# Attention scores evacuated as half, whole, half over pairs of units; side products at a stage border put at other steps

## The chip, the cores and the metric

One Trainium2 chip, one of its cores. The metric is device time in microseconds (us) of the whole program: the median over several executions, lower is better. PE is TensorE (matmuls), DVE is VectorE, ACT is ScalarE, POOL is GpSimd, SP is SyncE, which issues most DMAs. PSUM, where matmuls write, has 8 banks of 512 float32 numbers per partition.

## What is computed

Four residual layers over `x`, 2048 rows (32 x 64) of 256 features: a linear attention with learned feature maps, a feed-forward layer with weights of three values and 8-bit rows, an 8-bit softmax attention, and four small experts. The change lies in the third layer and where the second goes over into it. Cut to that:

```
# third layer: 16 heads of 16, 2048 queries against 2048 keys
q, k, v = _fq_sym(q * scale), _fq_sym(k), _fq_sym(v, axis=2)   # rounded to 8 bits
attn = einsum('bhqd,bhkd->bhqk', q, k)
attn = softmax(attn, axis=-1)
attn = _fq_unsigned(attn, axis=-1)       # 255 steps of each row's largest
out = einsum('bhqk,bhkd->bhqd', attn, v) @ Wp + bp
# second layer, per row:  x + bit_linear(gelu(bit_linear(rms_norm(layernorm(x)) , w1)), w2)
#   bit_linear rounds its rows to 127 steps of their largest magnitude
# first layer: kv = einsum('bhnf,bhne->bhfe', k_prime, v), the key-value products
```

## The kernel before, in words

**Units.** The third layer is cut into 256 units: 16 query tiles of 128 rows times 16 heads. A unit's scores are 128 x 2048 float32, twice what four PSUM banks leave over for a second copy, so they are made and evacuated in pieces. For unit u:

- PE (`scores`, L1664) makes the first half (1024 keys, two matmuls of 512 columns), later the second half.
- DVE copies each half from PSUM into one of four score buffers and keeps the running maximum in the same instruction: L1911 for the first half (called A(u) here), L1921 for the second, which starts from the first's maximum (B(u)). In the chip's profile each is a TENSOR_SCALAR_CACHE_REDUCE with a short DVE_READ_ACCUMULATOR behind it.
- POOL (L2041) makes the bias of the exponential from the maximum. ACT (L1994) takes exp over all 2048 numbers at once and writes 8-bit integers. SP (L1618) turns them by a DMA transpose. POOL (L2050, "widening") makes bf16 of them, five units behind. PE (L1760) multiplies them with the values, eight units behind, 16 matmuls of 16 columns.

Every engine works through its own list in order; semaphores join them. DVE's order before is A(u), B(u-1), A(u+1), B(u), ...; POOL's is bias(u), widening(u-5). A(u) may not overwrite a score buffer before exp(u-4) is done.

**Loop and border.** The first 32 units are written out one by one ("peeled", `at.first()`), the other 224 are a loop of 32 units run seven times. Into the peeled units the rest of the second layer is woven, for the last two of eight row groups: the functions `rest(k)` of each engine say what is done at unit k. The steps used below, at their places before:

- DVE L1856 to L1867 (k = 8, 9): the normed rows `z`, their gain and scales. ACT L1965, L1968 (k = 8): `z` rounded to integers. SP L1625 (u = 10): `z` turned by DMA. PE L1693 (`hidden`, k = 13 and 14): first products of the feed-forward layer, 8 matmuls of 512 columns. ACT L1974 (k = 10): their GELUs, with a table load before and after.
- DVE L1881 to L1888 (k = 15, 16), ACT L1979, L1982 (k = 14, 15): the same rounding for the hidden rows. SP L1630 (u = 16, 17): hidden rows turned. PE L1686 (`second`, k = 22, 23): second products. DVE L1798 (k = 24): added.
- SP's list interleaves these with the transposes of the units, `turn(u)`, and `turn(u)` itself waits for exp(u) and for widening(u-4).

At the end of each query tile DVE divides and stores a tile's output (L1928, L1931), once in 16 units.

**First layer.** In the last of its peeled steps (`step(l, a, b)` with `l.live and not follows(l)`), PE makes `hidden(a, 0)` and `hidden(a, 1)` (L613) ahead of both key-value products (L590); ACT evacuates in the same order (L763, L742), and then rounds the values (L840).

Of the kernel before, what the change touches and what calls it, by code (L numbers as in the profile page):

```python
# [39 lines left out]
TPG = 2  # L40
# [30 lines left out]
def build(nc, x, ctx_2048, mask_BxS2_ff1, L0_xattn_Wq, L0_xattn_bq, L0_xattn_Wk, L0_xattn_bk, L0_xattn_Wv,  # L71
# [8 lines left out]
    with ExitStack() as whole:  # L80
# [84 lines left out]
        attention_and_experts(nc, block, whole, tensors, bank, both, keep, qT, o_all, x_kept, L1_xattn_Wp, L1_ffn_gate_up_proj,  # L165
# [132 lines left out]
def front(nc, block, whole, tensors, ps, bank, bank16, both, keep, v1T, qT, x_rows, ctx_rows, x_kept, w1, w2, gamma, wq1, bq1, bp):  # L298
# [4 lines left out]
    with ExitStack() as stack:  # L303
# [200 lines left out]
        def _(pe):  # L504
# [134 lines left out]
            def step(l, a, b):  # L639
# [57 lines left out]
                if follows(l):  # L697
                    context_turned(l.n + 1)
                if a.live:
# [31 lines left out]
        def _(act):  # L731
# [52 lines left out]
            def step(l, a, b):  # L784
# [38 lines left out]
                if follows(l):  # L823
                    context_out(l.n + 1)
                if a.live:
                    due(act, hq_made, TPG * a.n)
                    hidden(a, 0)
                if follows(l):
                    keys_out(l.n + 1)
                if a.live:  # L830
                    hidden(a, 1)
                if l.live:
# [656 lines left out]
def attention_and_experts(nc, block, whole, tensors, bank, both, keep, qT, o_all, x_kept, wp, gu, dn, out_rows):  # L1489
# [3 lines left out]
    with ExitStack() as stack:  # L1493
# [12 lines left out]
        SA, SB, O_BANK = (0, 4), 2, 6  # L1506
# [32 lines left out]
        X_BANK, Y_BANK, Z_BANK = 4, 5, 7  # L1539
        SINGLE = BODY  # L1540
# [6 lines left out]
        O_COPY, R_COPY, Z_INT, GELU, H_INT, R_COPY7 = 1, 2, 5, 5, (11, 13), 14  # L1547
        Z_GAIN, Z_SCALE = TPG + 1, TPG + 5
# [6 lines left out]
        def home(at):  # L1555

            return SA[0] if at.first() and at.k < SINGLE else SA[at.k % 2]
# [6 lines left out]
        class At:  # L1564
# [5 lines left out]
            def before(self, lag):  # L1570
                return At(self.i, self.k - lag, self.peeled)

# [13 lines left out]
            def first(self):  # L1586
                return self.peeled and self.i == 0

# [24 lines left out]
        def _(sp):  # L1613
# [46 lines left out]
        def _(pe):  # L1660
            def scores(at, half):
                for n in range(2):
                    c = HALF * half + 512 * n
                    last = pe.matmul(bank((home(at), SB)[half] + n), q_tile[:, at.slot(), at.head() // 2, at.head() % 2, :],  # L1664
                                     keep["kT"][:, at.head() // 2, c:c + 512], start=True, stop=True)
# [31 lines left out]
            def rest(k):  # L1697
# [22 lines left out]
                if k == 14:  # L1720
                    pe.wait_ge(late_copied, GELU + 1)
                    hidden(bank(X_BANK), 1, 1)
# [361 lines left out]
```

## Time and profile before

| | us |
|---|---|
| three timed runs | 1012.72, 1017.8, 1018.9 (median 1017.8) |
| the profiled execution | 1015.25, its span 1013.5 |
| DVE / PE / ACT / POOL busy | 876.7 / 731.9 / 723.4 / 651.3 |

The span is what lies between the first and the last instruction of the profiled execution; its time has 1.75 us more around it. A group's row in the profile gives busy time, the mean of one instruction, and the idle time just ahead of it with what ended that. Timeline rows are: start, duration, engine, line, operation, output<-input with shapes, count, and in brackets the idle time before and the releaser. An instruction's duration can overlap with the next one's start, so a pace is read from start to start.

### The profile page before, as it was taken

How to read it: one execution, taken by the hardware profiler on the slowest of the kernel's cores; microseconds unless marked ns; L12 is line 12 of the kernel's file. 1: busy time of each engine (PE TensorE's matmuls, PEld its weight loads, DVE VectorE, ACT ScalarE, POOL GpSimd, SP SyncE). 2: the span in 40 equal slices, each digit the busy share in tenths (PEclk: the TensorE clock that was granted, in tenths of full speed). 3: DMA queues.
4: the chain of work that ended last, by engine and by line, in shares of the span. 5: the costliest groups of instructions: out<-in, count | busy, mean ns of one | idle time of the engine just before them, and what ended most of it. 6: DMA issues, size and time to landing. Idle time of an engine off the chain costs nothing.

```text
span 1013.5 us, 22150 instructions
## 1 busy us (share of the span) xinstructions
PE 731.9 (72%) x7484; PEld 454.9 (45%) x7573; DVE 876.7 (87%) x1633; ACT 723.4 (71%) x783; POOL 651.3 (64%) x637
## 2 busy tenths in 40 slices
PE   6888888987665667576666666666666766767898
PEld 5667677776422333233233323333333333325797
DVE  1868888889797899899999999999999999996433
ACT  3474555553776867889899899889899889896220
POOL 3323233333154778789889889889889889898200
PEclk9999999997776777778999889789878788797799
DMA  8212444431433749786566566556565565556311
GB/s 273 50 28 46 81 88 83 88 67 30 82 63 63 131 94 200 146 123 120 110 117 125 104 121 119 112 116 124 105 125 113 109 122 114 114 113 125 53 42 42
DMA packets 358535, 103.37 MB, mean 102 GB/s; under 512 B 345670, under 2 KB 356188, under 8 KB 358492
## 3 DMA queue, kind: packets, MB, share of 16 engines
q1 hardware_dynamic: 358288, 102.81, 51.5%
q8 instruction: 23, 0.38, 0.2%
q14 instruction: 20, 0.16, 0.0%
q10 hardware_dynamic: 204, 0.02, 0.0%
HBM read 13.39 MB, written 3.15 MB: 16 GB/s over the span
## 4 chain that ended last, share of the span: by engine, by line
DVE 31%; issue 27%; PE 8%; DMA 3%; ACT 2%; POOL 1%; DVEq 1%; SPq 1%; POOLq 0%; ACTq 0%
DVE s_score L1911 17%; DVE s_score L1921 11%; PE ps L1336 2%; DMA v1T<-s_prob 2%; ACT s_prob L1994 2%; PE ps L1295 1%; PE ps L1664 1%; PE ps L1346 1%; PE ps L1760 1%; PE ps L1320 1%; DMA late<-late 0%; DVE qT L1422 0%; DVE s_stats L1426 0%; DVE qT L1436 0%; SPq L1618 0%
## 5 line engine op out<-in xcount | busy, mean ns | idle before, releaser
L1994 ACT ACTIVATE s_prob<-s_score,s_bias,sq_tile 128x2048 uint8<-128x2048 f32 x256 | 535.7, 2093 | 80.9 <-POOL s_bias L2041 67.9
L2050 POOL TENSOR_SCALAR s_pT<-v1T 128x2048 bf16<-128x2048 uint8 x256 | 486.8, 1902 | 26.6 <-DMA v1T<-s_prob 5.4
L1664 PE MATMUL ps<-kT,v1T 128*128 128x512 bf16 x942 | 348.1, 449 | 213.5 <-DVE s_score L1921 188.3
L1921 DVE TENSOR_SCALAR_CACHE_REDUCE s_score<-ps,s_smax 128x1024 f32<-128x1024 f32 x256 | 327.6, 1280 | 7.2 <-PE ps L1664 7.1
L1911 DVE TENSOR_SCALAR_CACHE_REDUCE s_score<-ps 128x1024 f32<-128x1024 f32 x256 | 312.4, 1220 | 10.5 <-ACT s_prob L1994 9.1
L1664 PEld LDWEIGHTS ps<-kT,v1T 128*128 128x128 bf16 x1024 | 62.7, 100 | 357.6 <-DVE s_score L1921 339.3
L1760 PEld LDWEIGHTS ps<-x_all,s_pT 128*128 128x128 bf16 x4096 | 149.2, 100 | 90.4 <-issue 40.4
L1760 PE MATMUL ps<-x_all,s_pT 128*128 128x16 bf16 x4096 | 146.1, 172 | 6.1 <-POOL s_pT L2050 6.0
L2041 POOL TENSOR_SCALAR s_bias<-s_smax,sq_tile 128x1 f32<-128x1 f32 x256 | 68.4, 267 | 80.9 <-issue 33.4
L1173 POOL TENSOR_SCALAR f_k<-f_k 128x512 bf16<-128x512 f32 x8 | 5.0, 621 | 77.0 <-DVE f_k L1050 77.0
L1994 ACT ACTIVATION_READ_ACCUMULATOR s_prob<-s_score,s_bias,sq_tile 128x1 f32 x256 | 47.8, 187 | 0.0
L517 PE MATMUL ps<-f_ctxT,early 128*128 128x256 f32 x128 | 33.4, 409 | 2.0 <-ACT f_ctxT L753 2.0
L590 PEld LDWEIGHTS ps<-f_v,f_kp 128*128 128x128 f32 x256 | 33.2, 210 | 1.3 <-issue 0.3
L1422 DVE TENSOR_TENSOR qT<-ps,qT 128x1024 f32<-128x1024 f32 (+1 forms) x4 | 4.9, 1225 | 32.8 <-PE ps L1295 25.1
L590 PE MATMUL ps<-f_v,f_kp 128*128 128x68 f32 x256 | 32.7, 291 | 0.0
L1336 PE MATMUL ps<-qT,late 128*128 128x128 f32 x256 | 31.9, 287 | 0.8 <-ACT qT L1394 0.8
L1336 PEld LDWEIGHTS ps<-qT,late 128*128 128x128 f32 x256 | 31.8, 203 | 1.4 <-issue 1.1
L1476 POOL TENSOR_SCALAR s_veps<-s_mv 128x4 f32<-128x4 f32 x4 | 0.9, 232 | 48.5 <-DVE s_mv L1430 48.2
L560 PE MATMUL ps<-early,f_ctxT 128*128 128x256 f32 x128 | 29.6, 384 | 0.0
L517 PEld LDWEIGHTS ps<-f_ctxT,early 128*128 128x128 f32 x128 | 25.6, 206 | 6.8 <-ACT f_ctxT L753 2.6
L1142 POOL TENSOR_SCALAR f_var_a<-f_mv 128x2 f32<-128x2 f32 x8 | 1.8, 224 | 39.3 <-DVE f_mv L873 39.3
L560 PEld LDWEIGHTS ps<-early,f_ctxT 128*128 128x128 f32 x128 | 23.7, 190 | 3.2
(204 smaller groups left out, 929.2 us busy)
## 6 DMA issues: line engine op xcount, KB each, us to landing
v1T<-qT SPq DMA_DIRECT2D x32, 128.0 KB, 2.9
v1T<-s_prob SPq DMA_TRANSPOSE x256, 3.1
ctx<-in_ctx SPq DMA_DIRECT2D x8, 256.0 KB, 3.2
qT<-in_L_ffn_w SPq DMA_DIRECT2D x2, 1024.0 KB, 6.7
late<-in_L_ffn_gate_up_proj SPq DMA_DIRECT2D x4, 512.0 KB, 5.9
out<-qT SPq DMA_DIRECT2D x4, 512.0 KB, 2.6
x_all<-in_x SPq DMA_DIRECT2D x1, 1792.0 KB, 12.0
x_kept<-x_all SPq DMA_DIRECT2D x4, 256.0 KB, 2.4
```

The costliest lines, as they stand in the source:

```text
L517: last = pe.matmul(dst[:, oc * GR:oc * GR + GR], w[:, c, oc * P:oc * P + P], src[:, c, :], start=(c == 0), stop=(c == KC - 1))
L560: last = pe.matmul(bank(VK[i])[:, n * D:n * D + D], ctxT[:, c, i * P:i * P + P], w[:, c, :], start=(c == 0), stop=(c == KC - 1))
L590: last = pe.matmul(bank((PAIR0, PAIR1)[i] + j // 4)[:, n * (j % 4):n * (j % 4) + n], kp[:, i, j * P:j * P + P], v2[:, i, j].rearrange("p b ...
L1295: last = pe.matmul(self.both(self.OUT)[:, D * i:D * i + D], self.oT[:, c, :].rearrange("p (r e) -> p e r", e=E)[:, i, :], self.keep["wp"][ ...
L1336: last = pe.matmul(self.both((self.GATE, self.UP)[part])[:, cols], self.keep["gu"][:, c, e, n:n + P], self.yT[:, c, e * P:e * P + P], star ...
L1664: last = pe.matmul(bank((home(at), SB)[half] + n), q_tile[:, at.slot(), at.head() // 2, at.head() % 2, :], keep["kT"][:, at.head() // 2, c ...
L1760: last = pe.matmul(bank(O_BANK + v.slot())[:, cols], pT[:, v.k % NV, n, :], keep["v_int"][:, n, cols], start=(n == 0), stop=(n == KB - 1))
L1911: dve.tensor_scalar(score[:, n, 0:HALF], both(home(at)), 1.0, None, ALU.mult, ALU.max, accum_out=smax[:, n, 0:1]).then_inc(max_a, 1)
L1921: dve.tensor_scalar(score[:, n, HALF:ROWS], both(SB), 1.0, smax[:, n, 0:1], ALU.mult, ALU.max, accum_out=smax[:, n, 1:2]).then_inc(max_b, 1)
L1994: act.activation(prob[:, at.k % NP, :], score[:, n, :], ACT.Exp, bias=bias[:, n:n + 1], scale=sq_tile[:, at.slot(), 0, at.head():at.head() ...
L2041: pool.tensor_scalar(bias[:, at.k % NS:at.k % NS + 1], smax[:, at.k % NS, 1:2], sq_tile[:, at.slot(), 1, at.head():at.head() + 1], LN_UNSI ...
L2050: pool.tensor_scalar(pT[:, v.k % NV, :, :].rearrange("p (w j) q -> p w j q", j=2), words[:, v.k % NW, :].bitcast(U8).rearrange("p (w q j) ...
```

## The change

**In the loop**, two units make a pair, (u, u+1) with u even, with three DVE instructions in place of four: A(u+1), then all 2048 scores of u in one instruction (`all_scores`, called W(u) here, four banks), then B(u+1). Two layouts of the banks alternate from pair to pair: the whole in banks 0 to 3 with the halves in 4 and 5, or the whole in 2 to 5 with the halves in 0 and 1. PE makes A(u+1)'s two matmuls and the two of W(u) whose banks are free once W(u-2) has been evacuated, then waits for B(u-1), then makes W(u)'s other two; B(u+1) follows in the next step. POOL's, ACT's and SP's orders in the loop stay.

**In the peeled units** halves stay, in other banks. `z` is rounded on DVE (two TENSOR_SCALARs and one more, k = 10) and no longer on ACT; SP turns it at u = 8. The GELUs stand at ACT's k = 12 and the last of the first products at the end of PE's step 13, ahead of A(14)'s scores. The hidden rows' scales, roundings, transposes and second products, and what hangs on them, move one step later.

**In the first layer's last peeled step** PE makes the first key-value product ahead of `hidden(a, 0)` and the second ahead of `hidden(a, 1)`; ACT evacuates in that order.

Core of the diff (context and renamed lines cut):

```diff
+                if l.live and not follows(l):
+                    key_values(l, 0)
                 if a.live:
                     due(pe, z_turned, 16 * a.n + 16)
...
+                elif l.live:
+                    key_values(l, 1)
                 if a.live:
                     due(pe, gelu, TPG * a.n + 1)
                     hidden(a, 1)
-                if l.live:
+                if follows(l):
                     key_values(l, 0)
                     key_values(l, 1)
...
-        X_BANK, Y_BANK, Z_BANK = 4, 5, 7
-        SINGLE = BODY
+        X_BANK, Y_BANK, Z_BANK = 2, 3, 7
+        WHOLE, HALVES = (0, 2), (4, 0)
...
+        def whole_home(at):
+
+            return WHOLE[at.k // 2 % 2]
+
+        def half_home(at, half):
+
+            if at.first():
+                return (A_PEELED, B_PEELED if at.k < BODY - 1 else A_PEELED)[half]
+            return HALVES[at.k // 2 % 2]
+
+        def firsts(at):
+
+            return at.k + 1 if at.first() else BODY + BODY // 2 * (at.i - 1) + (at.k + 1) // 2
...
-                if u == 10:
-                    sp.wait_ge(late_copied, Z_INT)
+                if u == 8:
+                    sp.wait_ge(z_step, Z_INT)
                     sp.dma_start_transpose(zqT[:, :, :, :].rearrange("p i c q -> p (i c) q").bitcast(U16),
                                            zq[:, :, :].rearrange("p i d -> p (i d)").bitcast(U16)).then_inc(z_turned, 16)
-                if u in (16, 17):
-                    i = u - 16
+                if u in (17, 18):
+                    i = u - 17
                     sp.wait_ge(late_copied, H_INT[i])
...
+            def scores(at, home, blocks):
+                for n in blocks:
+                    last = pe.matmul(bank(home + n - blocks[0]),
+                                     q_tile[:, at.slot(), at.head() // 2, at.head() % 2, :],
+                                     keep["kT"][:, at.head() // 2, 512 * n:512 * n + 512], start=True, stop=True)
                 return last
...
-                    hidden(bank(X_BANK), 1, 1)
-                if k in (22, 23):
-                    pe.wait_ge(h_turned[k - 22], 16 * G)
+                if k in (23, 24):
+                    pe.wait_ge(h_turned[k - 23], 16 * G)
                     pe.wait_ge(late_copied, GELU + 4)
-                    second(bank(Y_BANK), k - 22)
...
+            def whole_order(at):
+
+                return ((2, 3), (0, 1)) if at.k // 2 % 2 == 0 else ((0, 1), (2, 3))
 
...
+                v = at.before(1)
+                if at.first():
+                    if at.k:
                         pe.wait_ge(max_a, at.k)
-                    elif at.at_least(2):
-                        pe.wait_ge(max_a, at.unit() - 1)
...
+                elif at.exists() and at.even():
+
+                    free, later = whole_order(at)
+                    pe.wait_ge(max_b, at.unit() - 1)
+                    scores(at.next(), half_home(at, 0), (0, 1)).then_inc(sa_mm, 1)
+                    scores(at, whole_home(at) + free[0], free)
+                    pe.wait_ge(max_b, at.unit())
+                    scores(at, whole_home(at) + later[0], later).then_inc(sb_mm, 1)
+                elif at.exists():
+
+                    pe.wait_ge(max_a, firsts(at))
+                    scores(at, half_home(at, 1), (2, 3)).then_inc(sb_mm, 1)
+                if at.first() and at.k == 13:
+                    pe.wait_ge(late_copied, GELU + 1)
+                    hidden(bank(X_BANK), 1, 1)
                 v = at.before(PV_LAG)
...
                     pe.wait_ge(o_made, E)
-                    pe.wait_ge(max_a, UNITS)
+                    pe.wait_ge(max_b, UNITS)
                     experts.first_turned(pe)
                 if k in (1, 3):
                     pe.wait_ge(experts_in, 16 * (2 * E + 1))
-                    pe.wait_ge(max_b, UNITS)
...
+                if k == 10:
+                    dve.wait_ge(z_step, Z_SCALE)
+                    for i in range(TPG):
+                        dve.tensor_scalar(zf[:, i, :], zf[:, i, :], zs[:, REC, i:i + 1], ROUND, ALU.mult, ALU.add
+                                          ).then_inc(z_step, 1)
+                    dve.wait_ge(z_step, Z_ROUND)
+                    dve.tensor_scalar(zq[:, :, :], zf[:, :, :], ROUND, None, ALU.subtract).then_inc(z_step, 1)
...
+            def four(home):
+                return ps[:, home:home + 4, :].rearrange("p b r -> p (b r)")
...
+            def first_half(at, n_first):
+
+                dve.wait_ge(sa_mm, n_first)
+                if at.at_least(NS):
+                    room(at)
+                n = at.k % NS
+                dve.tensor_scalar(score[:, n, 0:HALF], both(half_home(at, 0)), 1.0, None, ALU.mult, ALU.max,
+                                  accum_out=smax[:, n, 0:1]).then_inc(max_a, 1)
+
+            def second_half(v, home):
+
+                dve.wait_ge(sb_mm, v.unit() + 1)
+                dve.wait_ge(max_a, v.k + 1 if v.first() else firsts_of(v))
+                n = v.k % NS
+                dve.tensor_scalar(score[:, n, HALF:ROWS], both(home), 1.0, smax[:, n, 0:1], ALU.mult, ALU.max,
+                                  accum_out=smax[:, n, 1:2]).then_inc(max_b, 1)
...
+            def all_scores(at):
+
+                dve.wait_ge(sb_mm, at.unit() + 1)
+                room(at)
+                n = at.k % NS
+                dve.tensor_scalar(score[:, n, :], four(whole_home(at)), 1.0, None, ALU.mult, ALU.max,
+                                  accum_out=smax[:, n, 1:2]).then_inc(max_b, 1)
...
+                v = at.before(1)
                 if at.first():
+                    first_half(at, at.k + 1)
+                    if v.exists():
+                        second_half(v, half_home(v, 1))
+                elif at.even():
+                    if v.exists():
+                        second_half(v, HALVES[(at.k // 2 + 1) % 2])
+                    if at.exists():
+                        first_half(at.next(), firsts(at.next()))
+                        all_scores(at)
...
-                if k == 8:
-                    act.wait_ge(z_step, Z_SCALE)
-                    for i in range(TPG):
-                        act.activation(zf[:, i, :], zf[:, i, :], ACT.Copy, scale=zs[:, REC, i:i + 1], bias=ROUND
-                                       ).then_inc(late_copied, 1)
-                    act.wait_ge(late_copied, Z_INT - 1)
-                    act.activation(zq[:, :, :].rearrange("p i d -> p (i d)"), zf[:, :, :].rearrange("p i d -> p (i d)"),
-                                   ACT.Copy, bias=-ROUND).then_inc(late_copied, 1)
-                if k == 10:
+                if k == 12:
                     for n, b in enumerate((X_BANK, Y_BANK, Z_BANK, X_BANK)):
                         i, c = n // 2, 512 * (n % 2)
                         act.wait_ge(late_mm, HIDDEN_MM + n + 1)
...
```

**What moves on DVE, at the loop's head** (L1911/L1921 are A and B before; L1961, L1969 and L1981 are A, B and W now; REGISTER_ALU and ISA rows set what a wait compares with). Before:

```order
L1921 TENSOR_SCALAR s_score,s_smax<-ps,s_smax 128x1024
L1604 UNCONDITIONAL_BRANCH
L1604 ISA
L1909 REGISTER_ALU
L1911 TENSOR_SCALAR s_score,s_smax<-ps 128x1024
L1921 TENSOR_SCALAR s_score,s_smax<-ps,s_smax 128x1024
L1907 REGISTER_ALU
L1909 REGISTER_ALU
L1911 TENSOR_SCALAR s_score,s_smax<-ps 128x1024
L1921 TENSOR_SCALAR s_score,s_smax<-ps,s_smax 128x1024
```

Now:

```order
L1969 TENSOR_SCALAR s_score,s_smax<-ps,s_smax 128x1024
L1957 REGISTER_ALU
L1953 REGISTER_ALU
L1961 TENSOR_SCALAR s_score,s_smax<-ps 128x1024
L1978 REGISTER_ALU
L1953 REGISTER_ALU
L1981 TENSOR_SCALAR s_score,s_smax<-ps 128x2048
L1966 REGISTER_ALU
L1969 TENSOR_SCALAR s_score,s_smax<-ps,s_smax 128x1024
```

Where A, B, A, B stood there is now B of the odd unit before, A of the next odd one, W of the even one.

**What moves on PE, in the loop** (`ps<-kT,v1T` are score matmuls, `ps<-x_all,s_pT` those with the values; x4 counts what stands together). Before:

```order
L1664 MATMUL ps<-kT,v1T 128x512 x4
L1755 REGISTER_ALU
L1760 MATMUL ps<-x_all,s_pT 128x16 x16
L1743 REGISTER_ALU
L1664 MATMUL ps<-kT,v1T 128x512 x4
```

Now:

```order
L1687 MATMUL ps<-kT,v1T 128x512 x4
L1781 REGISTER_ALU
L1687 MATMUL ps<-kT,v1T 128x512 x2
L1792 REGISTER_ALU
L1797 MATMUL ps<-x_all,s_pT 128x16 x16
L1785 REGISTER_ALU
L1687 MATMUL ps<-kT,v1T 128x512 x2
L1792 REGISTER_ALU
L1797 MATMUL ps<-x_all,s_pT 128x16 x16
```

Four score matmuls per unit became, per pair, four, a wait, two, the value matmuls, two, the value matmuls.

**What moves on SP, in the peeled units** (`v1T<-s_prob` are the units' transposes, `early<-early` that of `z`, `late<-late` those of the hidden rows, `v1T<-qT` and `sq_tile<-sq` the queries of the next tile). The difference, - before, + now:

```order
-L1618 DMA_TRANSPOSE v1T<-s_prob 128x8x128 x10
-L1625 DMA_TRANSPOSE early<-early 128x4x128
-L1618 DMA_TRANSPOSE v1T<-s_prob 128x8x128 x3
-L1636 DMA_TRANSPOSE qT<-late 128x8x128 x2
-L1618 DMA_TRANSPOSE v1T<-s_prob 128x8x128 x3
-L1630 DMA_TRANSPOSE late<-late 128x8x128
+L1642 DMA_TRANSPOSE v1T<-s_prob 128x8x128 x8
+L1649 DMA_TRANSPOSE early<-early 128x4x128
+L1642 DMA_TRANSPOSE v1T<-s_prob 128x8x128 x5
+L1660 DMA_TRANSPOSE qT<-late 128x8x128 x2
```

`z` now goes behind eight units' transposes, not ten; the hidden rows' first one goes behind the next tile's queries.

## Rows read from the trace of the kernel before

**Rows 1.** The page's costliest groups: the exponential.
```profile
L1994 ACT ACTIVATE s_prob<-s_score,s_bias,sq_tile 128x2048 uint8<-128x2048 f32 x256 | 535.7, 2093 | 80.9 <-POOL s_bias L2041 67.9
```

**Rows 2.** Busy time by stretch (start:end, length, then engines), clock, DMA: twelve tiles; 6.8 us.
```profile
422.40:886.10 463.70, 313.61 (x3780) 144.25 (x3840) 461.78 (x794) 420.07 (x385) 416.36 (x385) 0.86 0.61 116
606.30:613.10 6.80, 6.15 (x59) 2.31 (x58) 6.80 (x12) 6.12 (x5) 6.28 (x6) 0.50 0.58 112
```

**Rows 3.** Timeline of DVE, 599 to 608 us: a tile's end, then steady units.
```profile
600.43 0.25 DVE L1928 RECIPROCAL s_rz<-s_z 128x16 f32<-128x16 f32 x1
...
601.16 1.21 DVE L1911 TENSOR_SCALAR_CACHE_REDUCE s_score<-ps 128x1024 f32<-128x1024 f32 x1
...
603.50 1.22 DVE L1911 TENSOR_SCALAR_CACHE_REDUCE s_score<-ps 128x1024 f32<-128x1024 f32 x1
...
604.65 1.28 DVE L1921 TENSOR_SCALAR_CACHE_REDUCE s_score<-ps,s_smax 128x1024 f32<-128x1024 f32 x1
...
605.85 1.22 DVE L1911 TENSOR_SCALAR_CACHE_REDUCE s_score<-ps 128x1024 f32<-128x1024 f32 x1
```

**Rows 4.** Timeline of DVE: A of units 48 and 240, twelve tiles apart.
```profile
422.44 1.22 DVE L1911 TENSOR_SCALAR_CACHE_REDUCE s_score<-ps 128x1024 f32<-128x1024 f32 x1
...
886.11 1.23 DVE L1911 TENSOR_SCALAR_CACHE_REDUCE s_score<-ps 128x1024 f32<-128x1024 f32 x1
```

**Rows 5.** Timeline of POOL, 368 to 374 us: two widenings with nothing to wait for.
```profile
371.22 1.90 POOL L2050 TENSOR_SCALAR s_pT<-v1T 128x2048 bf16<-128x2048 uint8 x1
...
373.56 1.90 POOL L2050 TENSOR_SCALAR s_pT<-v1T 128x2048 bf16<-128x2048 uint8 x1
```

**Rows 6.** Timeline of DVE, 245 to 253 us: one reduction at two lengths.
```profile
245.49 2.27 DVE L948 TENSOR_REDUCE f_vmax<-v1T 128x1 f32<-128x2048 f32 x1
...
251.69 1.21 DVE L931 TENSOR_REDUCE hs<-late 128x1 f32<-128x1024 f32 x1
```

**Rows 7.** Timeline of PE: score products at either clock; six products of 512 columns together.
```profile
603.64 0.60 PE L1664 MATMUL ps<-kT,v1T 128*128 128x512 bf16 x2 [1.64 <-DVE s_score L1921]
...
608.34 1.03 PE L1664 MATMUL ps<-kT,v1T 128*128 128x512 bf16 x2 [0.29 <-DVE s_score L1921]
...
311.22 2.72 PE L1693 MATMUL ps<-w,early 128*128 128x512 bf16 x6 [4.24 <-DMA early<-early]
```

**Rows 8.** Timelines of ACT, SP and DVE, 298 to 321 us: the border's first stall.
```profile
298.27 0.63 ACT L1968 ACTIVATE early<-early 128x512 bf16<-128x512 f32 x1
...
303.50 1.28 ACT L1974 ACT_TABLE_LOAD   x1
...
316.65 0.69 ACT L1974 ACTIVATE late<-ps,s_t_zs 128x512 f32<-128x512 f32 x1 [1.99 <-PE ps L1693]
...
308.51 1.26 SPq L1625 DMA_TRANSPOSE early<-early  x1
...
309.03 1.22 DVE L1911 TENSOR_SCALAR_CACHE_REDUCE s_score<-ps 128x1024 f32<-128x1024 f32 x1
...
320.96 1.22 DVE L1911 TENSOR_SCALAR_CACHE_REDUCE s_score<-ps 128x1024 f32<-128x1024 f32 x1 [4.84 <-ACT s_prob L1994]
```

**Rows 9.** Timelines of DVE and POOL: rounding in the first layer; a product beside a widening.
```profile
238.36 0.61 DVE L1026 TENSOR_SCALAR f_z<-f_z,f_zs 128x256 f32<-128x256 f32 x2
239.01 0.43 DVE L1030 TENSOR_SCALAR f_zq<-f_z 128x512 bf16<-128x512 f32 x1
...
291.05 2.29 DVE L1856 TENSOR_TENSOR early<-early,rows 128x512 f32<-128x512 f32 x1
...
290.90 1.90 POOL L2050 TENSOR_SCALAR s_pT<-v1T 128x2048 bf16<-128x2048 uint8 x1
```

**Rows 10.** Timelines of PE and DVE, 347 to 351 us: the border's second stall.
```profile
347.53 1.89 PE L1686 MATMUL ps<-w,late 128*128 128x256 bf16 x8 [2.40 <-DMA late<-late]
...
350.31 1.28 DVE L1921 TENSOR_SCALAR_CACHE_REDUCE s_score<-ps,s_smax 128x1024 f32<-128x1024 f32 x1 [3.50 <-PE ps L1664]
```

**Rows 11.** Timeline of PE, 236 to 258 us: first hidden product of the first layer's end.
```profile
242.31 1.49 PE L613 MATMUL ps<-w,f_zqT 128*128 128x512 bf16 x3 [3.56 <-DMA f_zqT<-f_zq]
```

More of the change, by code:

```diff
@@ L164, in build @@
         o_all = early[:, :].rearrange("p (t d) -> p t d", t=T)
-        attention_and_experts(nc, block, whole, tensors, bank, both, keep, qT, o_all, x_kept, L1_xattn_Wp, L1_ffn_gate_up_proj,
+        attention_and_experts(nc, block, whole, tensors, ps, bank, both, keep, qT, o_all, x_kept, L1_xattn_Wp, L1_ffn_gate_up_proj,
                               L1_ffn_down_proj, out_rows)
@@ L829, in step @@
                     keys_out(l.n + 1)
+                elif l.live:
+                    key_values(l, 1)
                 if a.live:
                     hidden(a, 1)
-                if l.live:
+                if follows(l):
                     key_values(l, 0)
@@ L1486, in gpsimd, with attention_and_experts @@
         self.steps(pool, step)
-def attention_and_experts(nc, block, whole, tensors, bank, both, keep, qT, o_all, x_kept, wp, gu, dn, out_rows):
+def attention_and_experts(nc, block, whole, tensors, ps, bank, both, keep, qT, o_all, x_kept, wp, gu, dn, out_rows):
     with ExitStack() as stack:
@@ L1571, in before, with next @@
                 return At(self.i, self.k - lag, self.peeled)
+            def next(self):
+                return At(self.i, self.k + 1, self.peeled)
             def exists(self):
@@ L1587, in first, with even @@
                 return self.peeled and self.i == 0
+            def even(self):
+                return self.k % 2 == 0
             def slot(self):
@@ L1660, in _ @@
         def _(pe):
[L1661 to L1665, printed above, removed]
+            def scores(at, home, blocks):
[3 more added lines that the diff above has]
+                                     keep["kT"][:, at.head() // 2, 512 * n:512 * n + 512], start=True, stop=True)
                 return last
@@ L1748, in step @@
                     rest(at.k)
-                v = at.before(1)
-                if v.exists():
-                    pe.wait_ge(max_b, v.unit())
-                    scores(v, 1).then_inc(sb_mm, 1)
+                    if v.exists():
+                        pe.wait_ge(max_b, v.unit())
+                        scores(v, half_home(v, 1), (2, 3)).then_inc(sb_mm, 1)
+                elif at.exists() and at.even():
[11 more added lines that the diff above has]
+                    hidden(bank(X_BANK), 1, 1)
                 v = at.before(PV_LAG)
@@ L1762, in step @@
                     last.then_inc(pv_mm, 1)
-                if at.first() and at.k == SINGLE - 1:
-                    pe.wait_ge(max_a, SINGLE)
+                if at.first() and at.k == BODY - 1:
+                    pe.wait_ge(max_a, BODY)
+                    scores(at, half_home(at, 1), (2, 3)).then_inc(sb_mm, 1)
                     pe.wait_ge(q_step, Q_INT + Q_OUT)
@@ new lines, in room @@
+            def room(at):
+                dve.wait_ge(exp_made, at.unit() - NS + 1)
+            def first_half(at, n_first):
[11 more added lines that the diff above has]
+                                  accum_out=smax[:, n, 1:2]).then_inc(max_b, 1)
@@ L1914, in step @@
                     rest(at.k)
-                v = at.before(1)
-                if v.exists():
-                    dve.wait_ge(sb_mm, v.unit() + 1)
-                    dve.wait_ge(max_a, v.unit() + 1)
-                    n = v.k % NS
-                    dve.tensor_scalar(score[:, n, HALF:ROWS], both(SB), 1.0, smax[:, n, 0:1], ALU.mult, ALU.max,
-                                      accum_out=smax[:, n, 1:2]).then_inc(max_b, 1)
+                    if v.exists():
+                        second_half(v, half_home(v, 1))
+                elif at.even():
+                    if v.exists():
+                        second_half(v, HALVES[(at.k // 2 + 1) % 2])
+                    if at.exists():
+                        first_half(at.next(), firsts(at.next()))
+                        all_scores(at)
```

59 lines of the change are left out of this document (25 added, 34 removed).

## The prediction, made before the changed kernel was timed

> **What bounds the kernel now.** I read the page's costliest groups first, then busy time by stretch, then the timelines of DVE, POOL and PE, and last the chain through the border. In twelve loop tiles DVE is busy 461.78 of 463.70 us, ACT 420.07, POOL 416.36 [rows 2]: DVE bounds the loop. Its slots, from start to start, are 604.65 - 603.50 = 1.15 for A and 605.85 - 604.65 = 1.20 for B [rows 3], so a unit takes 2.35. Once in 16 units a tile's division is followed by a gap, 601.16 - 600.43 = 0.73 [rows 3]. That makes 16 x 2.35 + 0.73 = 38.33 us per tile; measured are (886.11 - 422.44) / 12 = 38.64 [rows 4]. The missing 0.31 is of the stretches where PE is granted its lower level: the mean over the tiles is 0.86 of 2.4 GHz [rows 2], so with the other level at 0.50 [rows 2] some 28% of the time.
>
> Close behind comes POOL: where it waits for nothing, one widening follows the last by 373.56 - 371.22 = 2.34 [rows 5], 16 x 2.34 = 37.44 per tile. ACT's exponential of 2.09 [rows 1] is further off.
>
> The peeled units are bound otherwise, by waits: A(13) starts at 309.03, A(14) at 320.96 [rows 8], 9.58 over a unit's 2.35.
>
> **The sum's base** is the profiled execution, 1015.25, 2.55 below the median of the runs shown.
>
> **Loop: DVE.** A and B of every odd unit stay. Two instructions of 1024 on the even unit become one of 2048. No such instruction is in the trace. The nearest rows are a reduction at two lengths, 2.27 for 2048 and 1.21 for 1024 [rows 6]: the second 1024 cost 1.06. So W takes A's slot plus 1.06 to 1.07, 2.22. A pair is 1.20 + 1.15 + 2.22 = 4.57 in place of 4.70. Bounds: 4.70 (the second access costs as much as an instruction) and twice the 1.06, 4.47 or so. I take 4.57, since length is all that differs in the rows. A tile on DVE alone is 8 x 4.57 + 0.73 = 37.29, just under POOL's 37.44.
>
> **Loop: PE, the new wait.** Before, A and B had each their own banks and PE worked a half ahead. Now, when W(u-2) ends, PE makes four matmuls (A(u+1), W(u)'s free half), waits for B(u-1), and makes two more; DVE wants W(u) 1.20 + 1.15 = 2.35 after W(u-2)'s end. Queued behind that wait on PE are the products with the values and B(u+1); DVE waits for them all.
> - At 2.4 GHz a pair of matmuls starts 0.14 after its release (603.50 to 603.64) and takes 0.60 [rows 3, 7]. Four end near 1.34, the last two at 1.34 + 0.60 = 1.94; with 0.05 that I add for the hand-over to DVE 1.99, 0.36 to spare. Costs nothing; the cover is B and A of DVE.
> - At 1.2 GHz two matmuls take 1.03 and six in a row 2.72 [rows 7]. W(u) is there at 0.14 + 2.72 + 0.05 = 2.91, 0.56 late: a pair takes 5.13, 0.43 more than before.
>
> If all 28% of the time were so charged, a tile would take 37.29 + 0.28 x 8 x 0.56 = 38.54. A low stretch that falls where DVE is waiting anyway (a tile's end), and a lead that DVE has on PE, take part of that away; POOL's 37.44 is the floor. I take the middle, 38.0: 0.64 less than 38.64, over 14 tiles **-9.0**. Bounds: -16.8 (POOL's floor) and -1.4 (38.54).
>
> POOL's, ACT's and SP's instructions in the loop are the same. Two biases of a pair now come due close together, one after W and one after B, 1.20 apart; four score buffers cover that. Nothing.
>
> **Border.** Before, the integers of z were ready at 298.90, but SP, behind the transpose of unit 9, issued theirs at 308.51 [rows 8]; PE's first products waited 4.24 for them [rows 7], with ACT standing at its GELUs behind a table load (303.50) until the fourth at 316.65 [rows 8], and the exponentials behind that. Now:
> - DVE rounds z: 0.61 + 0.43 = 1.04 by the same instructions in the first layer [rows 9]. Beside a widening it may be longer: a product (291.05) took 2.29 and ended 0.54 after the widening that had begun at 290.90 [rows 9]. The upper bound is a whole widening waited for, 1.90 + 1.04 = 2.94. I take 2.0, in the middle. The Trainium skill ("SBUF — State Buffer", SBUF: two separate sides) calls the pair of ports that the two engines share an exclusive lock, held for a whole instruction; by that rule the step costs 2.94 if it meets a widening and the sum would be 0.9 higher, and rows 9 agree with it for an instruction with two inputs. A(13) moves to 311.0. ACT gets its time back, which had slack.
> - SP sends z two transposes earlier, so that PE's products no longer stop. ACT does exp(10) and exp(11) ahead of the GELUs: after A(13)'s start it needs 2.09 + 1.28 + 0.69 [rows 1, 8] to the end of the first GELU, 315.1 at the earliest. The last first products now stand on PE ahead of A(14) and wait for that GELU; two of these and two of A(14), 0.14 + 0.60 + 0.60 [rows 7], give 316.5 at the earliest. For POOL's bias, the products with the values between, and 1.03 for 0.60 at the lower clock, I add 1.5: A(14) at 318.0, a gain of 3.0 on 320.96. Bounds 0 and 4.5.
> - The second stall, 3.50 of DVE behind second products that had waited 2.40 for the hidden rows' transpose [rows 10]: they go one step later, but the first transpose now goes behind the next tile's two query transposes. One step is 2.35; I count 1.3 of the 3.50 as gained, with 0 and 3.50 as bounds.
>
> Border together **-4.3**, bounds 0 and -8. The tail of the stage (PE's first turning waits for the last B, not the last A) is worth at most one slot, 1.2, either way; nothing, since the tail waits for the last widening.
>
> **First layer.** The key-value products move ahead of `hidden`, which had 3.56 of idle before it [rows 11]. If they fitted into that idle, PE would end earlier; but they need their features evacuated, and ACT's rounding of the values comes after them in either order. PE's work is the same. I take 0, with 3.56 either way as bounds.
>
> **Sum:** 1015.25 - 9.0 - 4.3 = **1002**.
>
> **Rivals.**
> 1. *POOL's floor.* PE's six matmuls are hidden at either clock (or the clock stays up, as in the undisturbed tiles): 14 x (38.64 - 37.44) = 16.8, with the border's 4.3, gives 994. For it: before, DVE ran at 461.78 of 463.70 though the clock was low for 28%. Against: 2.91 against 2.35 leaves no room at 1.2 GHz.
> 2. *The pair buys nothing.* W costs 2.35, or a PE that is late at the lower clock takes back all that is saved (38.54 and more): 1015.25 - 4.3 = 1011. For it: the 0.56 is larger than the 0.13 saved. Against: the 2.27 of one long instruction.
> 3. *Slower: the clock falls more often.* Where DVE waits for PE, PE has just waited for DVE: four matmuls, a wait, two, and then a pause to the next W's end, where before its work came in even halves. With a share f of time at the lower level a tile takes 37.29 + 8 x 0.56 x f = 37.29 + 4.48 f; the loop loses from f = 0.30, the kernel from f = 0.37. At f = 0.60 a tile takes 39.98, 14 x 1.34 = 18.8 more, 1030 with the border's gain. For it: f is 0.28 already, and each late pair makes PE's idle longer. Against: the same matmuls in a shorter time, and 0.28 is what pauses of 1.64 and 0.29 [rows 7] already lead to. The Trainium skill ("TensorE: Matmul & The Clock Gate", A second HAM failure mode: psum-queue depth-cycling) tells of a kernel whose cycling through banks paused PE between groups often enough for the clock to swing between its levels; that would be this rival, 1030 at f = 0.60.
> 4. *The border doesn't gain*: the rounding waits for a widening, and PE's wait for a GELU takes the place of SP's. 1015.25 - 9.0 = 1006.
>
> **Chances.** Forecast, with the border's spread (998 to 1008, rival 4 in it): 0.48. Rival 1: 0.20. Rival 2: 0.20. Rival 3: 0.12. About 1%, 10 us, is what a measurement of this kernel can tell from no change. Faster by over 1%: 0.41 of the forecast's 0.48, and 0.20 of rival 1, 0.61. Within 1%: 0.07, rival 2's 0.20 and 0.04 of rival 3, 0.31. Slower: 0.08. The range, 990 to 1016, reaches from rival 1 with more of the border (994 - 4) to rival 2 without the border's gain (1011 + 4.3), and leaves out rival 3 and the ends.
>
> **What would show it.** On DVE, slots of 1.20, 1.15 and 2.22, and pairs of 4.57 to 4.68 in step with POOL's 2.34 where the clock is high; W idle 0.5 behind PE, and only that, where it is low; a granted clock near 0.86. At the border, z's transpose issued before 308.51 by two units' time, no idle of PE ahead of the first products, A(14) near 318 and the stall at the second products near 2. Wrong would be: W over 2.3; POOL idle while DVE waits for PE at the high clock; a clock under 0.8; A(14) at 320 or later; a last layer that starts as before though the loop is shorter.

## The result: 0.6% faster, less than half of what was forecast

The changed kernel takes 1011.95 us, the kernel before 1016.67 (medians of 20 runs each): ratio 0.9942, 95% interval 0.9923 to 0.9961. The ratio is over fast runs and leaves out the slowest run of the changed kernel, 1018.04; it makes 5.9 us of gain where the medians make 4.7. Forecast were 13.3 (9.0 and 4.3). 1011.95 lies in the range of 990 to 1016, but only about a third of the forecast gain came. Runs of the changed kernel lie between 1002.55 and 1018.04, and their times go with the clock (correlation -0.83 over the twenty): granted 0.838 over the kernel in one of 1017.3, 0.863 in that of 1002.55.

The profiled execution after took 1014.55 (span 1012.8), 0.7 less than that of before. Twelve tiles of the loop, from the exponential of unit 48 to that of unit 240, by stretch as in [rows 2] (length, then PE, PEld, DVE, ACT, POOL busy, clock):

```profile
428.12:891.25 463.13, 323.63 (x3782) 171.55 (x3840) 448.86 (x601) 419.65 (x385) 416.21 (x385) 0.83 0.61 116
```

Against [rows 2], DVE is busy 12.9 us less in the twelve tiles: the longer instruction saves what was promised, 12.9 / 96 = 0.134 on each pair. And DVE is now idle 14.3 of 463.1 us, where it was idle 1.9. A tile takes 463.13 / 12 = 38.59, before 38.64. The saving is there and is waited away. Who is waited for, from the page's costliest groups of after and from the waits in this stretch (engine, line, waited for: us, times, longest):

```profile
L1687 PE MATMUL ps<-kT,v1T 128*128 128x512 bf16 x943 | 344.8, 479 | 197.4 <-DVE s_score L1981 124.7
L1981 DVE TENSOR_SCALAR_CACHE_REDUCE s_score<-ps 128x2048 f32<-128x2048 f32 x112 | 256.3, 2289 | 14.5 <-PE ps L1687 12.4
```
```profile
PE ps L1687 <- DVE s_score L1981: 108.8, 96, 1.6
DVE s_score L1981 <- PE ps L1687: 10.6, 26, 0.6
DVE s_score L1981 <- ACT s_prob L2060: 1.1, 2, 0.6
```

PE waits for W in every pair, 1.1 us on the mean, and in 26 of the 96 pairs W then waits for PE, 0.41 on the mean. How that looks, DVE of after from 602 us on and PE beside it (start, duration, engine, line):

```profile
602.82 1.22 DVE L1961 TENSOR_SCALAR_CACHE_REDUCE s_score<-ps 128x1024 f32<-128x1024 f32 x1
603.96 2.29 DVE L1981 TENSOR_SCALAR_CACHE_REDUCE s_score<-ps 128x2048 f32<-128x2048 f32 x1
606.17 1.28 DVE L1969 TENSOR_SCALAR_CACHE_REDUCE s_score<-ps,s_smax 128x1024 f32<-128x1024 f32 x1
607.39 1.23 DVE L1961 TENSOR_SCALAR_CACHE_REDUCE s_score<-ps 128x1024 f32<-128x1024 f32 x1
...
609.09 2.29 DVE L1981 TENSOR_SCALAR_CACHE_REDUCE s_score<-ps 128x2048 f32<-128x2048 f32 x1 [0.47 <-PE ps L1687]
```
```profile
606.31 2.74 PE L1687 MATMUL ps<-kT,v1T 128*128 128x512 bf16 x6 [1.22 <-DVE s_score L1981]
```

Slots are 1.14 for A (602.82 to 603.96) and 2.21 for W (603.96 to 606.17). At 606.31, 0.14 after W's end, PE starts six products at its lower level; they end at 609.05 and W starts at 609.09, 609.09 - 606.17 = 2.92 after the W before it ended. The prediction had 2.91. Pairs in which the clock stays up take 4.56, those wholly at the lower level 5.14. From W to W, 46 pairs take 4.56 or 4.57 and 13 take 5.12 to 5.14; the others are late in part or hold a tile's end.

**The stretches around the loop.** The first layer's end took 28.13 from its last query features on PE (240.60) to A(0), 28.66 before (237.61 to 266.27). A(0) itself is 2.5 us later, since this execution had lost some 3 us by 47 us, in code that is the same in both: from 28 to 42 us its clock was 0.52, that of before 0.88. A(0) to the exponential of unit 32 took 115.7, before 118.2. Border, after:

```profile
268.73 1.23 DVE L1961 TENSOR_SCALAR_CACHE_REDUCE s_score<-ps 128x1024 f32<-128x1024 f32 x1 [0.22 <-issue]
...
302.01 1.75 DVE L1909 TENSOR_SCALAR early<-early,s_t_zs 128x256 f32<-128x256 f32 x2
303.79 0.43 DVE L1912 TENSOR_SCALAR early<-early 128x512 bf16<-128x512 f32 x1
...
313.60 1.22 DVE L1961 TENSOR_SCALAR_CACHE_REDUCE s_score<-ps 128x1024 f32<-128x1024 f32 x1
...
320.51 1.23 DVE L1961 TENSOR_SCALAR_CACHE_REDUCE s_score<-ps 128x1024 f32<-128x1024 f32 x1 [2.41 <-PE ps L1687]
...
348.98 1.28 DVE L1969 TENSOR_SCALAR_CACHE_REDUCE s_score<-ps,s_smax 128x1024 f32<-128x1024 f32 x1 [2.62 <-PE ps L1687]
```
```profile
301.45 1.90 POOL L2116 TENSOR_SCALAR s_pT<-v1T 128x2048 bf16<-128x2048 uint8 x1
```
```profile
304.71 1.27 SPq L1649 DMA_TRANSPOSE early<-early  x1
```
```profile
318.39 0.81 PE L1717 MATMUL ps<-w,early 128*128 128x512 bf16 x2 [3.29 <-ACT late L2040]
```

DVE rounds z in 1.75 + 0.43 = 2.18. SP turns it at 304.71, A(14) starts at 320.51 after 2.41 of idle, behind a PE that waited 3.29 for the first GELU; the second stall is 2.62.

### The profile page after: what moved, and what is told of

It reads as the page before. It is cut to its first block, busy times and chain, and to the rows that moved or that the text cites. A ratio compares the mean times of both kernels' runs of the same rounds, so it can differ in the third digit from the quotient of the medians.

```text
span 1012.8 us, 22038 instructions
## 1 busy us (share of the span) xinstructions
PE 748.4 (74%) x7485; PEld 488.1 (48%) x7573; DVE 864.9 (85%) x1412; ACT 722.5 (71%) x780; POOL 651.3 (64%) x637
## 4 chain that ended last, share of the span: by engine, by line
issue 30%; DVE 18%; PE 16%; DMA 3%; ACT 2%; DVEq 1%; SPq 1%; POOL 1%; POOLq 0%; ACTq 0%
PE ps L1687 10%; DVE s_score L1961 7%; DVE s_score L1969 5%; DVE s_score L1981 3%; DMA v1T<-s_prob 3%; PE ps L1344 2%; PE ps L1303 1%; ACT s_prob L2060 1%; PE ps L1354 1%; SPq L1642 1%; PE ps L1797 1%; PE ps L1328 1%; DVE qT L1430 0%; DVE qT L1444 0%; DMA late<-late 0%
## 5 line engine op out<-in xcount | busy, mean ns | idle before, releaser
L1981 DVE TENSOR_SCALAR_CACHE_REDUCE s_score<-ps 128x2048 f32<-128x2048 f32 x112 | 256.3, 2289 | 14.5 <-PE ps L1687 12.4
L1687 PEld LDWEIGHTS ps<-kT,v1T 128*128 128x128 bf16 x1024 | 80.7, 107 | 313.0 <-DVE s_score L1981 125.6
L1797 PEld LDWEIGHTS ps<-x_all,s_pT 128*128 128x128 bf16 x4096 | 151.8, 101 | 99.8 <-issue 59.0
L1969 DVE TENSOR_SCALAR_CACHE_REDUCE s_score<-ps,s_smax 128x1024 f32<-128x1024 f32 x144 | 184.1, 1279 | 3.0 <-PE ps L1687 2.6
L1961 DVE TENSOR_SCALAR_CACHE_REDUCE s_score<-ps 128x1024 f32<-128x1024 f32 x144 | 175.8, 1221 | 8.6 <-ACT s_prob L2060 5.2
```

The costliest lines, as they stand in the source:

```text
L1687: last = pe.matmul(bank(home + n - blocks[0]), q_tile[:, at.slot(), at.head() // 2, at.head() % 2, :], keep["kT"][:, at.head() // 2, 512 * ...
L1797: last = pe.matmul(bank(O_BANK + v.slot())[:, cols], pT[:, v.k % NV, n, :], keep["v_int"][:, n, cols], start=(n == 0), stop=(n == KB - 1))
L1961: dve.tensor_scalar(score[:, n, 0:HALF], both(half_home(at, 0)), 1.0, None, ALU.mult, ALU.max, accum_out=smax[:, n, 0:1]).then_inc(max_a, 1)
L1969: dve.tensor_scalar(score[:, n, HALF:ROWS], both(home), 1.0, smax[:, n, 0:1], ALU.mult, ALU.max, accum_out=smax[:, n, 1:2]).then_inc(max_b, 1)
L1981: dve.tensor_scalar(score[:, n, :], four(whole_home(at)), 1.0, None, ALU.mult, ALU.max, accum_out=smax[:, n, 1:2]).then_inc(max_b, 1)
```

## Experiments

The theory: the pairs save what their instructions say, 38.64 to 37.4 per tile, but at PE's lower level each pair takes 0.56 longer, and PE's pauses in this order go with a clock that falls more often. Rivals: DVE waits for something else (score buffers, POOL); the clock falls for another reason; the loop's gain is real and only the profiled execution unlucky.

**Products of half the size.** In `scores`, in the loop:

```diff
+                size = 512 if at.first() else 256
...
-                    last = pe.matmul(bank(home + n - blocks[0]),
+                    last = pe.matmul(bank(home + n - blocks[0])[:, 0:size],
...
-                                     keep["kT"][:, at.head() // 2, 512 * n:512 * n + 512], start=True, stop=True)
+                                     keep["kT"][:, at.head() // 2, 512 * n:512 * n + size], start=True, stop=True)
```

> The changed kernel, in whose loop each score product makes 256 of its 512 columns (the other half of each bank keeps old scores; DVE, ACT, POOL and SP do the same work). Theory: a pair loses time only where PE, at the lower clock, hands W over late (six products of 512 columns, 2.72, against 2.35). With half the columns the six take about 1.4 there, so W is never late: pairs of 4.56, tiles at 37.4 to 37.5 (POOL's 2.34 x 16 = 37.44) at whatever clock, the kernel about 14 x 1.15 = 16 us under the changed one, near 996. Rival: score buffers or POOL's biases hold W; then tiles stay at 38.3 or more.

Measured: 994.95, ratio 0.9778 (0.9749 to 0.9807), for a kernel that leaves half of the loop's score columns out. Twelve tiles:

```profile
423.94:873.00 449.06, 303.43 (x3842) 185.05 (x3840) 446.73 (x601) 419.62 (x384) 415.13 (x385) 0.50 0.63 120
```

The clock is at its lower level all the time, and a tile takes 37.42 nevertheless. DVE, ACT, POOL and SP do what they did, so score buffers and POOL's biases are ruled out as the cause: it is the length of PE's chain at 1.2 GHz (from W(u-2)'s end over the six products to W(u)), and with the chain short the whole loss is gone.

**The clock held up by added matmuls.** Behind the products with the values of odd units stand four matmuls whose results nobody reads, called the fill from here on:

```diff
                     last.then_inc(pv_mm, 1)
+                    n_fill = 4 if not v.even() else 0
+                    for _ in range(0 if v.peeled else n_fill):
+                        pe.matmul(bank(O_BANK + v.slot())[:, 256:512], keep["kT"][:, 0, 0:P],
+                                  keep["kT"][:, 0, 0:256], start=True, stop=True)
```

> The changed kernel with four more matmuls of 256 columns per pair on PE, behind the odd unit's products with the values, into unused columns of the output's bank: they fill part of the 1.1 us in which PE waits for W(u-2). Theory (PE's pauses make its clock fall, and the lower clock makes W late): granted clock over the loop above 0.95, tiles near 37.5, the kernel near 998. Rival (the clock falls for another reason): granted clock near 0.83 as before, and the fill, some 0.86 us at the lower level, makes low pairs 5.1 + 0.8 long: tiles of 39 to 40, the kernel 10 us slower than the changed one.

Measured: 998.1, ratio 0.9818 (0.979 to 0.9845); four runs lie within 996.6 to 999.01. Twelve tiles by stretch, then PE from 604 us on and DVE beside it:

```profile
424.66:873.30 448.64, 341.03 (x4226) 175.03 (x4224) 446.67 (x601) 419.88 (x384) 415.11 (x385) 1.00 0.63 120
```
```profile
604.61 0.60 PE L1802 MATMUL ps<-kT 128*128 128x256 bf16 x4
605.97 1.04 PE L1687 MATMUL ps<-kT,v1T 128*128 128x512 bf16 x4 [0.77 <-DVE s_score L1985]
607.18 0.60 PE L1687 MATMUL ps<-kT,v1T 128*128 128x512 bf16 x2 [0.17 <-DVE s_score L1973]
```
```profile
607.04 1.22 DVE L1965 TENSOR_SCALAR_CACHE_REDUCE s_score<-ps 128x1024 f32<-128x1024 f32 x1
...
608.18 2.28 DVE L1985 TENSOR_SCALAR_CACHE_REDUCE s_score<-ps 128x2048 f32<-128x2048 f32 x1
```

Work that nobody needs makes the kernel some 14 us faster than the changed one by the medians: in the rows shown PE's pause for W is 0.77 in place of 1.22, the clock is at its upper level throughout, and W's products are done at 607.18 + 0.60 = 607.78, ahead of 608.18, when A is over and W begins. A tile takes 448.64 / 12 = 37.39, which is 16 x 2.337, the pace of POOL's widenings from start to start. Both levels of the clock have now given nearly the same tile, once PE's chain fits. The fill shortens PE's pause and adds work to it at once; the runs do not show which of the two holds the clock.

**The loop's pairs alone**, the border and the first layer in the order of before:

```diff
-                if u == 8:
-                    sp.wait_ge(z_step, Z_INT)
+                if u == 10:
+                    sp.wait_ge(late_copied, Z_INT)
```

(and so on for every step of `rest`, z's rounding back on ACT, and the first layer's key-value products).

> The pairs in the loop alone; the border's and the first layer's steps at their places of before. Theory: full-clock pairs of 4.56 and low ones of 5.13 with the clock low for about a third of the time give tiles of 38.3 to 38.7, between 0 and 4 us gained on before; the border takes 113 us from the first exponential to that of unit 32, as before, A(14) 54.7 after A(0). Rival (most of the gain is the loop's, the profiled execution was an unlucky one): tiles of 38.0, 9 us gained.

Measured: 1015.67, ratio 0.9984 (0.9959 to 1.001). A second profile of the pairs, with the same picture:

```profile
428.78:891.55 462.77, 336.74 (x3841) 171.59 (x3840) 448.53 (x601) 419.72 (x384) 415.11 (x385) 0.83 0.61 116
```

38.56 per tile at a clock of 0.83: the changed kernel's profile was no outlier. The pairs alone are worth 1.2 us by the medians, and about 4 at most by the interval.

**The border alone**, on the kernel before: `rest` of each engine as in the change, halves in the loop, and the first layer in the order of before (its expectation begins with the first layer moved as well; the kernel has it unmoved).

> The border's and the first layer's steps moved as in the change; the loop with two halves per unit as before. Theory: 2.4 us of the border (113.1 from the first exponential to that of unit 32 falls to 110.7) and 0.5 in the first layer (from its last query features on PE to A(0), 28.66 falls to 28.1), tiles at 38.6: 3 us gained on before. Rival: the border's gain is eaten before the loop or depends on the loop's banks: 0. (The first layer's move is not in this kernel; its 0.5 is read from the changed kernel's trace.)

Measured: 1016.4, ratio 0.9994 (0.9969 to 1.002), so in time nothing that can be told from 0 or from 3. In its trace A(0) to the exponential of unit 32 takes 114.3, 3.9 less than before, and the loop 38.63 per tile.

**The same fill in the kernel before**, two matmuls of 256 columns behind every unit's products with the values:

```diff
                     last.then_inc(pv_mm, 1)
+                    for _ in range(0 if v.peeled else 2):
+                        pe.matmul(bank(O_BANK + v.slot())[:, 256:512], keep["kT"][:, 0, 0:P],
+                                  keep["kT"][:, 0, 0:256], start=True, stop=True)
```

> The kernel before, with two added matmuls of 256 columns per unit (four per two units, as e2_fill has per pair). Theory: the clock stays up, and the halves' loop then runs at its own pace of DVE, 16 x 2.35 + 0.73 = 38.33 per tile, 14 x 0.31 = 4.3 under before's: about 1012.5. The pairs are then worth 38.33 - 37.39 = 0.94 per tile at the full clock. Rival (the fill helps by itself, whatever the loop): a tile near 37.4, the kernel near 1000.

Measured: 1017.69, ratio 1.0021 (0.9998 to 1.0044): no gain. Twelve tiles, and one of the places where DVE loses time:

```profile
434.36:898.05 463.69, 326.19 (x4230) 176.04 (x4228) 459.40 (x793) 419.75 (x384) 416.17 (x385) 0.97 0.61 116
```
```profile
456.99 0.59 PE L1764 MATMUL ps<-kT 128*128 128x256 bf16 x2
457.37 1.71 PE L1664 MATMUL ps<-kT,v1T 128*128 128x512 bf16 x4
```
```profile
458.47 1.23 DVE L1914 TENSOR_SCALAR_CACHE_REDUCE s_score<-ps 128x1024 f32<-128x1024 f32 x1 [0.41 <-PE ps L1664]
```

From A to A, five of twelve tiles take the expected 38.33 (38.32 to 38.34), and six take 38.9: behind PE's pause at a tile's end the clock is low for a moment, and there the added matmuls themselves stand ahead of the scores. So the low clock does cost the halves their 0.31 per tile, as the prediction read it, but the fill gives it back in the other tiles. The rival falls: a clock of 0.97 gives the halves 0.31 in the best tiles and nothing in sum, so the fill is worth what it is only together with the pairs.

**Half the fill** (`n_fill = 2` for odd units):

> The changed kernel with two added matmuls of 256 columns per pair in place of e2_fill's four. Theory (PE's pauses decide): half the fill shortens the pause by half as much; either it still holds the clock at 1.00 and gives tiles of 37.4 and 998, or the clock lies between 0.83 and 1.00 and the tile between 37.4 and 38.6 with it, in proportion (3.5 us per tile per unit of low share). A tile above 38.6 would speak against it.

Measured: 998.8, ratio 0.9837 (0.9793 to 0.9881).

```profile
425.67:876.20 450.53, 334.05 (x4033) 160.84 (x4032) 447.09 (x601) 419.78 (x385) 416.20 (x385) 0.94 0.63 119
```

| added per pair | clock | tile, us | DVE idle in twelve tiles, us |
|---|---|---|---|
| 0 | 0.83 | 38.59 | 14.3 |
| 2 | 0.94 | 37.54 | 3.4 |
| 4 | 1.00 | 37.39 | 2.0 |

By the clock the share of time at the lower level is 0.34, 0.12 and 0 in these rows. A low share of 0.12 gives 0.15 over the floor of 37.39 where the expected proportion would give 0.4: the first part of the low time costs less than the rest. The trace has the reason: DVE waits for PE in three pairs only, where the changed kernel has 26 (us, times, longest).

```profile
DVE s_score L1985 <- PE ps L1687: 1.4, 3, 0.5
```

Three times 0.56 over twelve tiles is 0.14 per tile. The rest of the low time hit pairs in which W was not made late by it.

**Parts of the border with the clock held.** With the fill, first the first layer alone, then also the border in the order of before:

> e2_fill with the first layer's last peeled step in the order of before. With the loop's clock held, small differences can be read. Theory from the traces (last query features of the first layer on PE to A(0): 28.7, 27.8, 28.7 in the order of before; 28.1, 25.7, 25.3 in that of the change): the move is worth 0.5 to 3.4 us, so this kernel is that much slower than e2_fill's 998.1. Rival, as the prediction had it: 0.

> e2_fill with the border and the first layer both in the order of before: the pairs and the fill alone. Theory: the border is worth 2.5 to 3.9 us (from the traces: A(0) to the exponential of unit 32 is 118.2 and 118.3 in the order of before, 115.7 and 114.3 in that of the change), so this one is 2.5 to 3.9 slower than e7_fill_first_layer_before. The prediction had 4.3. Rival: 0, the border's gain is given back ahead of the loop.

Measured: 1000.24, ratio 0.9841 (0.9799 to 0.9884), and 1000.47, ratio 0.9852 (0.9807 to 0.9897). The first layer's 2.1 us against 998.1 are in the expected range, but the intervals overlap, and the trace says it better: the end of the first layer takes 28.66 in e7's and e8's, and 25.30 in e2_fill's:

```profile
240.03:265.33 25.30, 14.39 (x156) 11.62 (x155) 24.34 (x42) 13.20 (x16) 7.82 (x8) 0.80 0.35 71
```

Granted clock there 0.80, before 0.58. PE's first key-value product, in the changed kernel and in e2_fill:

```profile
245.58 3.65 PE L590 MATMUL ps<-f_v,f_kp 128*128 128x68 f32 x16 [3.83 <-DVE f_qpT L932]
```
```profile
245.00 2.53 PE L590 MATMUL ps<-f_v,f_kp 128*128 128x68 f32 x16 [3.83 <-DVE f_qpT L932]
```

Six traces with the key-value products ahead of `hidden` take 25.3 to 28.1, six with the order of before 27.8 to 29.0.

The border's expectation was missed: 0.2 by the medians in place of 2.5 to 3.9. In e8's trace A(14) comes late as in the kernel before, but the second stall, 3.50 in [rows 10], is hardly there:

```profile
348.11 1.28 DVE L1958 TENSOR_SCALAR_CACHE_REDUCE s_score<-ps,s_smax 128x1024 f32<-128x1024 f32 x1 [0.49 <-PE ps L1679]
```

The hidden rows' transpose was waited for 0.66 instead of 2.40, and the second products ran at the upper level (1.05, not 1.89). So the second stall changes by 3 us between kernels with the same order in the border, as much as the border's move is worth. Over all twelve traces A(0) to the exponential of unit 32 takes 114.3 to 116.7 in the eight with the border of the change and 115.7 to 119.2 in the four with that of before: the move wins some 2 us on the mean, and the two ranges overlap.

**The four matmuls once more, and in the peeled units too** (`range(0 if v.peeled and v.i else n_fill)`):

> e2_fill once more, beside the next one and with more rounds: 998 again, 16 to 19 us under before, tiles of 37.4 with the clock at 1.00.

> e2_fill with the same four added matmuls per pair in the peeled units too (from unit 8 on). Theory: PE's pauses there (its clock is 0.75 to 0.77) are several us long, for which 0.6 us of fill is too little to hold the clock; where the clock is low the fill costs 0.86 per pair, part of it ahead of waited-for products: 0 to 3 us slower than e2_fill. Rival: the clock rises over 0.85 there, and the second products (1.89 at the lower level, 1.04 at the upper) and the scores behind them come earlier: 2 us faster.

Measured: 997.38, ratio 0.9794 (0.9766 to 0.9821), and 997.76, ratio 0.9823 (0.9796 to 0.9849). The peeled units' clock goes from 0.76 to 0.80 by the fill, and the time stays: PE's pauses there, such as the 3.29 before the GELU, are longer than the 0.6 of fill.

## Point by point

- **W's price: right.** 2.21 from start to start against 2.22, a pair 4.56 against 4.57.
- **PE's new chain: right in each of its numbers.** 0.14 after W's end, six products in 2.74 (2.72), W 0.56 late, a pair of 5.14 (5.13). At the upper level it is hidden.
- **How much of it is charged: the step that failed.** The prediction saw 38.54 per tile if all low time were charged, 37.44 if none, and took the middle, 38.0, because DVE would have a lead on PE and low stretches would fall into waits. Measured: 38.59 and 38.56, over the upper bound. Two terms were too small. First, of a lead there is none: PE's products for W(u) start from W(u-2)'s end, so a late W delays the next start by as much, and DVE's three instructions leave no gap to win it back. Second, the share of low time was held at 0.28 in the forecast; it became 0.34 (clock 0.83 for 0.86), the mechanism of rival 3 in small. With 37.29 + 4.48 x 0.34 the prediction's own formula gives 38.81. Of its 1.52 over 37.29, 1.30 were paid, 0.86 of it, where the forecast charged 0.71 of 1.25, 0.57 of it. By these figures, an estimate, 0.37 of the missing 0.59 per tile is the larger part charged and 0.22 the larger share. The loop was mis-sized: 9.0 forecast, 0.6 (14 x 0.045) in the profiled execution, and e3 bounds it by its interval at about 4.
- **Rival 1's floor: right as a floor**, 37.39 to 37.42 measured for 37.44. It needs what the kernel did not have, a chain that fits or a clock that stays up.
- **Rival 2 describes the loop best**: the pair's saving is given back. It gave 1011, and 1011.95 came; that the two lie so close is in part luck, as the border's 4.3 in that sum is not resolved in time.
- **Rival 3 (slower) didn't come**: its break-even share in the loop was 0.30 by the formula, and at 0.34 the loop is even. The Trainium skill ("TensorE: Matmul & The Clock Gate", A second HAM failure mode: psum-queue depth-cycling) has the pauses between groups of products make the clock swing; e2_fill agrees in that the clock is at 1.00 and no longer at 0.83 once matmuls stand in the pause.
- **Rounding on DVE: 2.18 for 2.0.** The widening beside it ran from 301.45 to 303.35, and the first two instructions, alone 0.61 [rows 9], ended at 303.76, 0.41 after it. The Trainium skill ("SBUF — State Buffer", SBUF: two separate sides) has a lock held for a whole instruction. By it the two would have ended at 303.35 + 0.61 = 303.96, an estimate; the trace agrees with most of that wait, as they ended 0.20 earlier. The step stayed under 2.94; the widening had been under way for 0.56 when it began, so not a whole one was waited for.
- **A(14): right in its step, in part by luck in its place.** 51.78 after A(0), forecast 318.0 - 266.27 = 51.73. The step that the prediction worked out, from A(13) to A(14), took 6.91 for 7.0; it is 6.9 to 7.1 in seven of the eight traces with this order (8.0 in e10's) and 11.8 to 11.9 in the four with that of before. But A(13) itself lies 44.9 to 46.5 after A(0) in the eight, by a delay ahead of the rounding of z that no run explains, and A(14) 51.8 to 54.5. The second stall was 2.62 where 2.2 was counted on; in the other seven traces it is 1.5 or less. The border's total in traces is 2.5 (after) and 3.9 (border alone) for 4.3; in time it isn't resolved.
- **The first layer: missed.** 0 forecast. In traces 0.5 to 3.4 us are won, within the bounds of 3.56 but for a reason that was not named. PE's idle is not filled: it waits 3.83 for the features where it waited 3.56 for a DMA. What gets shorter is the products behind, without the wait of 1.27 for ACT that stood between the two `hidden`, and in e2_fill at a higher clock, 2.53 for 3.65 in the first key-value product. With that, ACT's rounding of the values starts 13.1 us after the last query features in e2_fill, 16.4 in the changed kernel, 16.9 before. Why the clock is higher in one trace of this order than in another isn't shown.

What stays open: how the 4.7 us of the medians divide. The parts in traces (0.6 loop, 2.5 to 3.9 border, 0.5 to 3.4 first layer) reach it, but the two kernels with parts alone measured 1.2 and 0.4 under before, with intervals of some 2.5 either way.

## What to carry to other kernels

When a change shortens the engine that bounds and lengthens a chain on another from release to release, compare the chain's length at the lower clock with the time that the bounding engine leaves it. In a closed loop a late release is not won back, so a middle between all and nothing needs a reason: here 1.30 of the formula's 1.52 were paid. With little low time less is paid, 0.25 of 0.54 in e6. Ask too what the new order does to the pauses of TensorE, since the share of low clock read from the kernel before is not that of the kernel after. Matmuls that compute nothing, put into a pause that is left over anyway, can be worth more than the change itself, but only where the clock's level is on the path: in the kernel before they were worth nothing in sum.

## What was not expected

- Four matmuls of 256 columns per pair, 0.60 us in 4.56, move the clock from 0.83 to 1.00, and two to 0.94. With them nine runs lie between 992.5 and 999.6; without them twenty lie between 1002.55 and 1018.04: much of that spread goes with the clock.
- With half the columns per product PE stayed at the lower level throughout (0.50), and that kernel, which leaves work out, has the lowest median, 994.95: in this loop a high clock is worth nothing where the chain is short enough.
- In a stage that is the same in all kernels (28 to 42 us) the clock was 0.88 in five of the twelve traces and 0.52 to 0.58 in seven, whatever the change. Between the executions before and after it went with some 3 us, more than the first layer's and the loop's changes there.
